# Attention and group norm on one core: the norm work of the next image placed in other slots, and the shift row transposed one unit earlier

## What was changed

The next image's four loads, the moments, the statistics and the norm are placed in other slots. Moments of the first half are taken in slot 0 (units 1 and 2) instead of slot 1, those of the second in slot 1 (units 1 and 2) instead of slot 2; the statistics in slot 1, units 4 and 6, instead of slot 2, units 5 and 6. The norm of the two halves is in slots 2 and 6, units 1, 3, 5 and 7 of ScalarE, instead of slots 3 and 7; the subtractions for xn_lo follow in slots 2 and 6 and in unit 0 of slots 3 and 7. The first load for image n + 2 is now issued in slot 7 of image n. The filter jobs are in slots 1, 2, 4 and 5 instead of 1, 3, 5 and 6. The transpose of the shift row is the last ring item of unit 6 ("d") instead of the first of unit 7 ("a"). The loop has one pass less, and its last pass is written out behind it with the load two images ahead left out (the same hunk in every engine's program; shown here for VectorE and the DMA queue).

```diff
@@ -47,7 +47,7 @@
 C_ID, C_GRP, C_ONE, C_ROWI, C_ROWP, C_COLI, C_COLP, C_END = 0, 128, 256, 320, 354, 388, 424, 460
 
 UC = 192
-UNIT_SLOTS = (1, 3, 5, 6)
+UNIT_SLOTS = (1, 2, 4, 5)
 UQ = B * len(UNIT_SLOTS)
 
 PAIRS = B // 2
@@ -99,10 +99,10 @@
     tiles = [("max", first + k) for k in range(MAX_QUOTA[u])] if nxt else []
     at = {"a": tiles[0:1], "b": tiles[1:2], "c": tiles[2:]}
     at["d"] = [("value", u // 2)] if v_units and u % 2 else []
+    if nxt and u == UNITS - 2:
+        at["d"].append(("shift", 0))
     if u in stat:
         at["d"].append(("stat", stat.index(u)))
-    if nxt and u == UNITS - 1:
-        at["a"].append(("shift", 0))
     if prev and u == 2:
         at["d"].append(("den", 0))
     return at
@@ -111,7 +111,7 @@
 def stat_units(s, more):
 
     if more:
-        return (5, 6) if s == 2 else ()
+        return (4, 6) if s == 1 else ()
     return (1, 3) if s == 4 else ()
 
 
@@ -393,16 +393,16 @@
                 sp.wait_ge(s1["u_pool"], 9 + 9 * q + (1, 5, 9)[n])
                 sp.dma_start(u_unit[q][:, 4 * n:4 * n + 4], u_w[n][:].rearrange("p a l n -> p (a l) n")).then_inc(s1[f"u_out{n}"], 16)
 
-            def load_x(img, s):
-
-                if s == 1:
-                    sp.wait_ge(s1["xn_hi"], 8 * (img + 1))
-                if s in (2, 3):
-                    sp.wait_ge(s_stat, (img + 1) * STAT_STEPS + NC * (s - 1))
-                if s == 4:
-                    sp.wait_ge(s1["xn_hi"], 8 * (img + 1) + 4)
-                half = (s - 1) % 2
-                sp.dma_start(xs[:], x_img[img + 1][:, :, half * HALF:(half + 1) * HALF]).then_inc(s1["x_loaded"], 16)
+            def load_x(img, n):
+
+                if n == 0:
+                    sp.wait_ge(s1["xn_hi"], 8 * img)
+                if n in (1, 2):
+                    sp.wait_ge(s_stat, img * STAT_STEPS + NC * n)
+                if n == 3:
+                    sp.wait_ge(s1["xn_hi"], 8 * img + 4)
+                half = n % 2
+                sp.dma_start(xs[:], x_img[img][:, :, half * HALF:(half + 1) * HALF]).then_inc(s1["x_loaded"], 16)
...
@@ -435,8 +435,10 @@
                     store_unit(len(UNIT_SLOTS) * img + k, 2)
                     if more or k < len(UNIT_SLOTS) - 1:
                         load_unit(len(UNIT_SLOTS) * img + k + 1)
-                if 1 <= s <= 4 and more:
-                    load_x(img, s)
+                if s == 3 and more:
+                    load_x(img + 1, 3)
+                if s == 7 and more and ahead:
+                    load_x(img + 2, 0)
                 if not more:
                     if s == 1:
                         sp.wait_ge(s1["xn_hi"], 8 * B)
@@ -464,6 +466,10 @@
                     sp.dma_start(xr[1 - s // HPH][:], src).then_inc(s1[f"xr_loaded{1 - s // HPH}"], 16)
                 if prev:
                     send_sums(img * HPI + s - 1)
+                if s == 0 and ahead:
+                    load_x(img + 1, 1)
+                if s == 1 and more:
+                    load_x(img + 1, 2)
                 if s in UNIT_SLOTS:
                     store_unit(unit, 0)
                 if nxt:
@@ -486,12 +492,16 @@
             move_qk(0, 0, 0, first=True)
             move_qk(1, 0, 0, first=True)
             load_unit(0)
+            load_x(1, 0)
             send_shift(0, 0)
             slot(0, 0, prev=False)
-            with sp.Fori(0, B - 1) as i:
+            with sp.Fori(0, B - 2) as i:
                 for s in range(1, HPI):
                     slot(i, s)
                 slot(i + 1, 0)
+            for s in range(1, HPI):
+                slot(B - 2, s, ahead=False)
+            slot(B - 1, 0, ahead=False)
             for s in range(1, HPI):
                 slot(B - 1, s, nxt=s < HPI - 1, more=False)
...
@@ -896,10 +909,8 @@
                         evacuate_pv(h - 1)
                     if r < 2 and u % 2 and (s < HPH or more):
                         qk_evacuate(t + 1, r, u // 2)
-                    if s == 3 and more and u >= 4:
-                        normed(img + 1, 0, u - 4)
-                    if s == 7 and more and u < 4:
-                        normed(img + 1, 1, u)
+                    if s in (2, 6) and more and u % 2:
+                        normed(img + 1, s // HPH, u // 2)
 
                     if s in UNIT_SLOTS:
...
@@ -1382,27 +1399,24 @@
                         if s == 7 and u == 7:
                             dve.wait_ge(s1["x1_stored"], 16 + 16 * (2 * B - 1))
                             make_v(0, 0)
-                    if s == 2 and u == 5 and more:
+                    if s == 1 and u == 3 and more:
                         aggregate()
                     items = ring_items(u, nxt, prev, proj and r == 2, stat_units(s, more))
                     for place in "abcd":
                         if place == "c":
-                            if s == 3 and more and u >= 5:
-                                split_norm(img + 1, 0, u - 5)
-                            if s == 4 and more and u == 0:
-                                split_norm(img + 1, 0, 3)
-                            if s == 7 and more and 1 <= u < 5:
-                                split_norm(img + 1, 1, u - 1)
+                            if s in (2, 6) and more and u in (2, 4, 6):
+                                split_norm(img + 1, s // HPH, u // 2 - 1)
+                            if s in (3, 7) and more and u == 0:
+                                split_norm(img + 1, s // HPH, 3)
                         if place == "d" and u == 0 and prev:
                             add_tile(h - 1, (s - 1) % HPI, SEG - 1)
                         if place == "d" and u >= 2:
                             add_tile(h, s, u - 1)
-                        if place == "d" and more and (s, u) in ((1, 3), (1, 5), (2, 3), (2, 4)):
-                            half = s - 1
-                            if u == 3:
-                                dve.wait_ge(s1["x_loaded"], 64 * img + 16 * (half + 1))
-                            for c in (0, 1) if u == 3 else (2, 3):
-                                moments(c, half, xs[:, c])
+                        if place == "d" and u in (1, 2) and (s == 0 and ahead or s == 1 and more):
+                            if u == 1:
+                                dve.wait_ge(s1["x_loaded"], 64 * img + 16 * (s + 1))
+                            for c in (0, 1) if u == 1 else (2, 3):
+                                moments(c, s, xs[:, c])
                         for kind, a in items[place]:
                             if kind == "max":
...
@@ -1463,14 +1477,17 @@
                 max_item(0, m)
             shift_item(0, 0)
             slot(0, 0, prev=False)
-            with dve.Fori(0, B - 1) as i:
+            with dve.Fori(0, B - 2) as i:
                 ring.loop(i)
                 step.loop(i)
                 for s in range(1, HPI):
                     slot(i, s)
                 slot(i + 1, 0)
-            ring.done(B - 1)
-            step.done(B - 1)
+            ring.done(B - 2)
+            step.done(B - 2)
+            for s in range(1, HPI):
+                slot(B - 2, s, ahead=False)
+            slot(B - 1, 0, ahead=False)
             for s in range(1, HPI):
                 slot(B - 1, s, nxt=s < HPI - 1, more=False)
             add_tile(B * HPI - 1, HPI - 1, SEG - 1)
```

More of the change, by code:

```diff
@@ L427, in load_slab, with slot @@
                              u_dram[:, 2 * at:2 * at + 2, ky * NC * C:(ky + 1) * NC * C]).then_inc(s2[f"u_loaded{n % NU}"], 16)
-            def slot(img, s, prev=True, nxt=True, more=True):
+            def slot(img, s, prev=True, nxt=True, more=True, ahead=True):
                 t = img * 2 + s // HPH
@@ L722, in _ @@
             slot(0, 0, prev=False)
-            with pe.Fori(0, B - 1) as i:
+            with pe.Fori(0, B - 2) as i:
                 ring.loop(i)
@@ L727, in _ @@
                 slot(i + 1, 0)
-            ring.done(B - 1)
+            ring.done(B - 2)
+            for s in range(1, HPI):
+                slot(B - 2, s)
+            slot(B - 1, 0)
             for s in range(1, HPI):
@@ L937, in _ @@
             slot(0, 0, prev=False)
-            with act.Fori(0, B - 1) as i:
+            with act.Fori(0, B - 2) as i:
                 for s in range(1, HPI):
@@ L1080, in _ @@
             slot(0, 0, prev=False)
-            with pool.Fori(0, B - 1) as i:
+            with pool.Fori(0, B - 2) as i:
                 for s in range(1, HPI):
```

## The program it belongs to

```python
# layer 0: _gn is a group norm over 32 groups of 16 channels
x = x + attention(_gn(x), Wq, bq, Wk, bk, Wv, bv)
#   q, k, v = t @ W.T + b, with t the 1024 tokens of 512 channels;
#   8 heads of 64; their reshape to (B * 8, 1024, 64) makes each group of
#   128 tokens attend within itself, over 8 * 128 = 1024 rows
#   attn = softmax(q @ k.T / 8);  wv = attn @ v
# layer 1: the masked, rectified group norm, convolved 3x3
x = x + conv3x3(maximum(_gn(x) * mask, 0), weight) + bias
```

## The kernel as it stood

| what | value |
| --- | --- |
| median time | 2764.5 us |
| the profiled execution: its own time, its span | 2762.23 us, 2760.4 us |
| TensorE busy (weight loads beside it) | 2575.8 us, 93% (1002.7 us, 36%) |
| VectorE, ScalarE, GpSimd busy | 2090.1, 1086.2, 1164.1 us (76%, 39%, 42%) |
| TensorE on the chain that ended last | 77% (VectorE 11%, issue 5%, the rest 2% each or less) |
| DMA | 309.10 MB, mean 112 GB/s |
| TensorE idle ahead of the score tiles for the maxima (L620), in the whole span | 43.8 us |
| TensorE idle ahead of the first and second part of the scores (L645) | 41.3 and 21.3 us |
| TensorE idle ahead of the projections (L602) | 15.1 us |
| granted clock of TensorE, mean | 0.976 |

### Its profile

How to read it: one execution, slowest core, us unless ns; L and a number is a source line. 1 busy time by engine, 2 the same in 40 slices (tenths; PEclk the granted TensorE clock), 3 DMA queues, 4 the chain that set the end, 5 groups by cost and what they waited for, 6 DMA issues and landing times.

```text
span 2760.4 us, 39733 instructions
## 1 busy us (share of the span) xinstructions
PE 2575.8 (93%) x11312; PEld 1002.7 (36%) x11312; DVE 2090.1 (76%) x2832; ACT 1086.2 (39%) x1801; POOL 1164.1 (42%) x907
## 2 busy tenths in 40 slices
PE   5989999998999999999899999987599999999998
PEld 2333333333333333333333333322144444444443
DVE  5787788778678778877877877779768968968714
ACT  3444435444454544455444355435323122122100
POOL 3445546655645655565555455564801103003000
PEclk9999999999999999999999999998799999999999
DMA  4233143242433315233331532421154554653524
GB/s 134 67 94 98 46 124 90 61 123 58 107 79 82 101 49 133 69 94 85 90 108 26 143 90 62 118 92 67 62 211 159 181 206 162 233 182 134 198 95 165
DMA packets 209777, 309.10 MB, mean 112 GB/s; under 512 B 80272, under 2 KB 129552, under 8 KB 209552
## 3 DMA queue, kind: packets, MB, share of 16 engines
q1 hardware_dynamic: 209552, 306.36, 36.5%
HBM read 202.88 MB, written 52.69 MB: 93 GB/s over the span
## 4 chain that ended last, share of the span: by engine, by line
PE 77%; DVE 11%; issue 5%; DMA 2%; ACT 2%; POOL 2%; DVEq 0%; SPq 0%; ACTq 0%; POOLq 0%
PE bank L747 27%; PE bank L657 14%; PE bank L602 12%; PE bank L645 11%; PE bank L620 6%; PE bank L612 4%; DVE nmax L1139 3%; DVE prob_sum L1133 2%; PE bank L634 2%; DMA q_b<-shift 1%; DVE val L1156 1%; ACT xn_hi L809 1%; POOL prob_sum L983 1%; DVE nt L209 1%; PE bank L628 0%
## 5 line engine op out<-in xcount | busy, mean ns | idle before, releaser
L1139 DVE TENSOR_REDUCE nmax<-bank 128x1 f32<-128x512 f32 x1024 | 661.2, 683 | 224.6 <-PE bank L620 217.3
L829 ACT ACTIVATE prob<-bank 128x512 f32<-128x512 f32 x1024 | 554.9, 594 | 691.6 <-PE bank L645 665.2
L747 PE MATMUL bank<-v,u_slab 128*128 128x512 f16 x3456 | 749.8, 380 | 3.4 <-DVE v L1307 3.4
L983 POOL TENSOR_TENSOR prob_sum<-prob_sum,prob 128x512 f32<-128x512 f32 x384 | 553.6, 1442 | 439.7 <-ACT prob L829 438.2
L657 PE MATMUL bank<-prob,val 128*64 128x512 f32 x2048 | 520.6, 628 | 2.3 <-ACT prob L829 2.3
L747 PEld LDWEIGHTS bank<-v,u_slab 128*128 128x128 f16 x3456 | 338.8, 98 | 413.4 <-DVE v L1307 5.1
L620 PE MATMUL bank<-k_a,q_a 128*128 128x512 f16 x1024 | 393.6, 388 | 43.8 <-DVE nmax L1139 28.8
L1133 DVE TENSOR_TENSOR prob_sum<-prob_sum,prob 128x512 f32<-128x512 f32 x384 | 380.6, 991 | 24.6 <-DVE shift L1149 16.8
L645 PE MATMUL bank<-q_a,k_a 128*128 128x512 f16 x1024 | 320.6, 385 | 41.3 <-ACT prob L829 40.4
L645 PE MATMUL bank<-q_b,k_b 128*128 128x512 f16 x1024 | 312.2, 387 | 21.3 <-DMA q_b<-shift 21.2
L1034 POOL TENSOR_TENSOR t_a<-tab_mem 128x1224 f32<-128x1224 f32 x16 | 50.1, 3131 | 447.3 <-DVEq L1256 435.0
(11 more groups left out here) (119 smaller groups left out, 2649.2 us busy)
## 6 DMA issues: line engine op xcount, KB each, us to landing
u_slab<-u_scratch SPq DMA_DIRECT2D x72, 1024.0 KB, 5.0
tile<-x_scratch SPq DMA_DIRECT2D x34, 1024.0 KB, 7.5
xs<-x SPq DMA_DIRECT2D x28, 1024.0 KB, 5.8
u_scratch<-u_w SPq DMA_DIRECT2D x96, 192.0 KB, 2.2
q_a<-qk_hi SPq DMA_DIRECT2D x64, 256.0 KB, 5.6
den_sb<-recip_scratch SPq DMA_DIRECT2D x128, 128.0 KB, 2.9
x_scratch<-xr SPq DMA_DIRECT2D x16, 1024.0 KB, 4.9
xr<-x SPq DMA_DIRECT2D x15, 1024.0 KB, 8.7
```

The lines of the kernel that those rows point to most:

```text
L747: mm = pe.matmul(bank_at(pos, co)[:].rearrange("p (i n) -> p i n", i=2), slab[:, l, c, co * P:(co + 1) * P], image[v][:, 2 * c:2 * c + 2, ...
L829: act.activation(prob[:, (2 * u + e) % 8], sc_bank[bank_turn(s * 16 + 2 * u + e, 16 * HPI)[0]][:], ACT.Exp, scale=float(D) ** -0.5).then_i ...
L983: nc.gpsimd.tensor_tensor(acc, in0, prob[:, (2 * kc + 1) % 8], ALU.add).then_inc(s1["sum1"], 1)
L1139: dve.tensor_reduce(nmax[:, m // 2, m % 2:m % 2 + 1], src[:], AX.X, ALU.max, negate=True)\
```

## Expected

TensorE was taken to bound layer 0. Of 8.6 us of waits an image 7.5 us were to go, less 1.5 us charged: 6.0 us, 42 us in seven images, so 2722 us, range 2697 to 2752 us.

## Measured

Change in run time: -2.6%.

The changed kernel takes 2691.62 us (median of four runs, 2690.37 to 2693.31) against 2764.64 us before on the same chip: ratio 0.9739, 95% interval 0.9727 to 0.975, or 73 us less. The forecast was 2722 us, the range 2697 to 2752 us: faster as forecast, but by 73 us instead of 42, and outside the range.

What follows compares the result with a forecast made beforehand.

Steps and rivals of the forecast that it cites:

- only waits can go: TensorE in layer 0: none of its work is removed, so at most 11.1 us of idle time an image can be had.
- The image row that the prediction rested on: One layer 0 image of 236 us, with TensorE busy 224.86 us and VectorE 185.82 us.
- 8.6 us of waits: TensorE's waits an image, gathered in slots 2, 3 and 7: exp 4.1, bank 1.8, DMA 1.5, statistics 1.2; 7.5 us to go.
- The charge of 1.5 us: Cost an image of VectorE work carried from slot 1 into slot 2, mostly hidden by three banks and TensorE's unit 7 projection.
- the 6.0 us forecast: Net gain an image: 7.5 us of waits gone less 1.5 us charged; 42 us in seven images.
- VectorE's overrun in slot 1: Slot 1 of 29.3 us, VectorE already busy 24.63 us, also takes the statistics: 4.2 us too much, carried into slot 2.
- The 8.9 us that the forecast gave the statistics: VectorE's time for the statistics, 866.57 to 875.45 us in the profile before, added to slot 1.
- The forecast's price for the earlier shift row: No longer behind the statistics, the shift row was to leave about one pair of weighings earlier; no separate time given.

## Review

### Why the prediction was wrong

**The main cause of the 73 us** is that the norm of the next image left the two short slots, 3 and 7, in which TensorE has no projections to work on while it waits. With both norms put back into them, and the rest of the change kept, the kernel took 2735.1 us against 2691.6 us: 43 of the 73 us. Most of that is idle time of TensorE, 31 us over the seven images in which another is prepared; of the 10 us of busy time, three more stretches at half clock explain 5 us. The earlier transpose of the shift row (from which the DMA fills q_b for the next slot) gave 8 us when it was the only edit to the kernel before (2754.2 against 2762.6 us). The rest, some 20 us, came with the moments, the statistics and their loads in slots 0 and 1 and the filter jobs in other slots; the filter jobs put back alone took 2694.1 us, which can't be told from the changed kernel. How the 20 us divide was not run apart, nor was the norm moved alone in the kernel before. The shares depend on the order: taken out of the changed kernel alone, the earlier transpose was worth 25 us.

**The step that failed: "only waits can go".** The prediction took TensorE's busy time, 224 us an image, as fixed, since none of its work was removed, and summed the waits alone. Busy time fell by 3.8 us an image, 28.9 us over the span, with the same 11312 matmuls. Two stretches of about 3.4 us an image had run at 1.2 GHz instead of 2.4 GHz, each beside a gap of TensorE at a border of slot 3; the changed kernel has one in seven images instead of fourteen. By the trace one microsecond at half clock costs half a microsecond, so 13 x 3.4 / 2 = 22 us. That this is a price of its own is shown twice. With the transpose moved alone in the kernel before, an image with two such stretches took 235.3 us and the next, with none and the same waits, 232.5 us. And when one gap of some 5.7 us an image was put into the changed kernel, the clock fell beside it in seven of seven images and the kernel took 58.5 us more, where the seven gaps alone are 39 us. The norm's place is not what moved the clock most: with both norms put back, four of the fourteen stretches were there, so 10 x 3.4 / 2 = 17 of the 22 us came with the rest of the change. The Trainium skill, "TensorE: Matmul & The Clock Gate", section "What's actually happening", puts it so: "the default state is throttled, and activity releases the throttle". The traces agree: in the seven images of both kernels the clock is at its lower level only beside TensorE's gaps. It was 0.71 and 0.82 in stretches of 5 us of which 2.8 and 2.7 us were busy, and the changed kernel's one stretch begins right behind gaps of 1.4 and 1.4 us. The image row that the prediction rested on had 0.99 in its clock column against 1.00 for a full slot, and this was not followed up.

**The waits were sized rightly.** The prediction named 8.6 us of waits an image (exp, the shift row's bank, its DMA, the statistics) and expected 7.5 us of them to go. Over the matching rows they fell from 8.6 us to 1.1 us (0.8 behind exp, 0.3 behind the DMA). The charge of 1.5 us for VectorE late in slots 1 and 2 was also near: a value projection now waits 1.4 us behind VectorE at the head of slot 2. Net idle time fell by 6.1 us an image, against the 6.0 us forecast, and by 41.9 us in the span against 42 us. With the clock's 22 us added, the same sum would have given 2700 us, inside the range. The last 7 us are busy time for which no stretch at half clock was counted, 5 us in the seven images and 2 us outside. Matmuls in a row start 0.22 us apart and last 0.38 us, so each gap that goes takes some 0.16 us of busy time with it; with about seven fewer gaps over 0.25 us an image that may be the 5 us, but no run shows it by itself, and the cause stays open.

**VectorE's overrun in slot 1** was put at 4.2 us a slot, and it did not stop TensorE much. (The 8.9 us that the forecast gave the statistics hold 0.7 us of another operation, a sum of probabilities, which the slot's busy time had already.) By the trace of the changed kernel the long end of the statistics, 1034.57 to 1042.57 us, does run on into slot 2, which has VectorE busy 30.37 of 34.20 us and TensorE idle for 2.8 us. But the shift row is read ahead of it, at 1034.15 us:

```profile
1034.20:1068.40 34.20, 31.41 (x142) 11.36 (x138) 30.37 (x53) 17.94 (x33) 19.41 (x19) 1.00 0.48 120
```

With the transpose put back behind the statistics, TensorE had one gap of 4.9 us an image, and the kernel took 25 us more (2716.5 us). The forecast's price for the earlier shift row, a pair of weighings, was not what mattered; its place in front of the statistics was.

### What to carry to other kernels

Put side work of the vector engines into stages in which TensorE has more of its own work, and count both the waits that this removes and the clock: read the granted clock in short stretches around each gap, since busy time with an unchanged count of matmuls still shrinks when the gaps go. Where one item in a fixed order releases the next stage, it goes in front of long chains of small operations, and only moves forward with profit if the work that feeds it is on time as well. Two moves may be worth more together than alone: here the earlier shift row was worth 8 us by itself and 25 us with the others, since by itself it met a new wait of 1.6 us an image behind a minimum that the norm had made late.

### What the runs showed of the hardware

Where the clock falls isn't fixed by one gap's length. A gap of 2.4 us at the end of slot 3 had a stretch at half clock beside it in every image of the kernel before; in the run with the shift row alone it was absent in one image of the same execution; in the changed kernel one of seven images had one in slot 2, behind gaps of 1.43 and 1.36 us, while the image before it had gaps of 1.44 and 1.36 us there and none. It took 2.1 us more than the 225.5 us of that image:

```profile
749.01:976.66 227.65, 221.94 (x982) 82.18 (x980) 181.87 (x281) 113.72 (x208) 130.29 (x108) 0.99 0.33 91
```

The small operations of the statistics, 128x4 elements, take 0.16 us or about 1.2 us. VectorE's timeline in the changed kernel, and below it GpSimd's of the same stretch (start, us, engine, line, operation):

```profile
1035.30 0.16 DVE L209 TENSOR_TENSOR nt<-rstd 128x4 f32<-128x4 f32 x1
...
1037.46 1.19 DVE L209 TENSOR_TENSOR nt<-rstd 128x4 f32<-128x4 f32 x1
1038.68 1.20 DVE L211 SCALAR_TENSOR_TENSOR nt<-nt,ve 128x4 f32<-128x4 f32 x1
...
1042.41 0.16 DVE L217 SCALAR_TENSOR_TENSOR nbias<-gmv,rstd 128x4 f32<-128x4 f32 x1
```
```profile
1036.14 1.26 POOL L1003 TENSOR_TENSOR den_sb<-pv_sb,den_sb 128x512 f32<-128x512 f32 x1 [2.46 <-DMA den_sb<-recip_scratch]
1037.37 1.26 POOL L997 TENSOR_TENSOR prob_sum<-prob_sum,prob 128x512 f32<-128x512 f32 x1
1038.59 1.26 POOL L1010 TENSOR_TENSOR xr<-xr,den_sb 128x512 f32<-128x512 f32 x1
```

The long ones each end with one of GpSimd's operations (here 1037.46 + 1.19 = 1038.65, beside 1037.37 + 1.26 = 1038.63), the short ones lie where GpSimd is idle. The Trainium skill, "SBUF — State Buffer", section "SBUF: two separate sides", describes a pair of ports that a VectorE operation with two inputs in SBUF and a GpSimd operation that reads SBUF hold by turns, each for its whole instruction. The trace agrees. Here a chain of small steps took 8 us (1034.57 to 1042.57 us); its five long ones take 5.6 us, where at 0.16 us each they would take 0.8 us.
